# Reordering the last two batches of a fused cross-attention and FFN kernel: one store, two projections and the vector queue

**Profile.** One profiled execution on the slowest core, in us unless ns is written; L12 is line 12 of the kernel. 1 busy time (PEld: TensorE's weight loads), 2 busy tenths in 40 slices (PEclk: granted clock), 3 DMA queues, 4 the chain that ended last, 5 costly groups with the idle time before them and its releaser, 6 DMA issues.

```text
span 190.8 us, 3743 instructions
## 1 busy us (share of the span) xinstructions
PE 165.2 (87%) x1216; PEld 92.9 (49%) x1216; DVE 139.2 (73%) x297; ACT 127.2 (67%) x223; POOL 99.6 (52%) x138
## 2 busy tenths in 40 slices
PE   7988899766999999999999999999998699599450
PEld 2454433443258445745673566357535552388230
DVE  3467679899299829994999499559966965336974
ACT  2027559875777699869967995896398666513651
POOL 1736053904775766588468926490777232506410
PEclk9999999999999999999999999999999999969955
DMA  5878960011511250127013601331133025200054
GB/s 154 240 208 253 385 196 3 0 21 40 139 45 34 49 150 9 34 69 240 9 43 102 197 14 41 124 113 21 38 114 123 8 45 153 86 3 2 0 182 148
DMA packets 17955, 18.29 MB, mean 96 GB/s; under 512 B 4496, under 2 KB 14224, under 8 KB 17936
## 3 DMA queue, kind: packets, MB, share of 16 engines
q1 hardware_dynamic: 17936, 18.05, 32.4%
HBM read 11.56 MB, written 4.42 MB: 84 GB/s over the span
## 4 chain that ended last, share of the span: by engine, by line
PE 46%; ACT 24%; issue 16%; DVE 9%; POOL 2%; DMA 1%; SPq 0%; ACTq 0%; POOLq 0%; DVEq 0%
ACT probs L570 7%; PE den_ps L1226 5%; PE pv_ps L1226 5%; PE front_ps L1110 5%; PE score L1295 4%; PE score L1167 4%; ACT u L535 4%; ACT u L613 3%; PE rear_ps L1247 2%; PE front_ps L1093 2%; PE score L1136 2%; ACT weighed L603 2%; PE score L1165 2%; ACT q_hi L565 2%; PE front_ps L1271 2%
## 5 line engine op out<-in xcount | busy, mean ns | idle before, releaser
L837 DVE TENSOR_REDUCE negmax<-score 128x16 f32<-128x1024 f32 x32 | 38.1, 1219 | 19.9 <-PE score L1142 19.9
L570 ACT ACTIVATE probs<-score 128x1024 f32<-128x1024 f32 x32 | 30.9, 1017 | 12.8 <-PE score L1170 12.8
L444 POOL TENSOR_TENSOR x_all<-x_all,bo_tg 128x1024 f32<-128x1024 f32 x8 | 19.2, 2404 | 24.4 <-DVE rden_rows L861 24.4
L434 POOL TENSOR_TENSOR att<-rden_wide,pv 128x512 f32<-128x512 f32 x14 | 17.6, 1276 | 9.1 <-DMA rden_wide<-rden_scratch 8.9
L1142 PE MATMUL score<-k_hi,q_hi 64*128 64x256 f32 x128 | 18.7, 370 | 0.0
L1167 PE MATMUL score<-qf,k_pairs 32*128 32x512 f32 x128 | 18.2, 640 | 0.0
L407 POOL TENSOR_SCALAR mbias<-mask_ti 128x512 bf16<-128x512 int32 x8 | 15.6, 1948 | 3.4 <-PE score L1170 2.8
L1185 PE MATMUL pv_ps<-probs,v_ones 64*32 64x512 f32 x112 | 15.2, 601 | 0.5 <-ACT weighed L603 0.5
L1136 PE MATMUL score<-cb,mbias 64*128 64x512 bf16 x64 | 12.5, 384 | 3.4 <-ACT probs L570 2.8
L1185 PE MATMUL den_ps<-probs,v_ones 64*32 64x512 f32 x112 | 15.2, 601 | 0.0
L527 ACT ACTIVATE z<-x_all,minus_mean,rstd 128x256 f32<-128x256 f32 x28 | 14.5, 592 | 0.0
(11 more groups left out here) (180 smaller groups left out, 383.5 us busy)
## 6 DMA issues: line engine op xcount, KB each, us to landing
rden_wide<-rden_scratch SPq DMA_DIRECT2D x14, 256.0 KB
out_dram<-x_all SPq DMA_DIRECT2D x6, 512.0 KB, 3.1
x_all<-in_x_dram SPq DMA_DIRECT2D x1, 2560.0 KB, 15.7
mask_ti<-in_mask_t_dram SPq DMA_DIRECT2D x16, 128.0 KB, 4.7
pv<-weighed SPq DMA_DIRECT2D x56, 32.0 KB, 2.0
x_all<-in_x_dram SPq DMA_DIRECT2D x2, 512.0 KB, 6.8
out_dram<-x_all SPq DMA_DIRECT2D x4, 256.0 KB, 2.1
x_all<-in_x_dram SPq DMA_DIRECT2D x2, 256.0 KB, 2.8
```

Of the source, the lines that this page charges most:

```text
L434: pool.tensor_tensor(att[:, m], rden_wide[:, m], pv[r % 2][:, m], ALU.mult).then_inc(att_ready, 1)
L444: pool.tensor_tensor(x_all[:, f], x_all[:, f], bo_tg[:].unsqueeze(1).broadcast_to((P, TILES, D)), ALU.add).then_inc(xres_ready, 1)
L570: nc.scalar.activation(probs[:, 2 * g:2 * g + 2], score[g % 2][:, :].rearrange("p (a s) -> p a s", a=2), ACT.Exp, scale=float(DK) ** -0.5) ...
L837: nc.vector.tensor_reduce(negmax[:, n], score[n % 2][:, :].rearrange("p (h j) -> p h j", h=H), AX_X, ALU.max, negate=True).then_inc(max_do ...
```

**Timings so far.**

| | before |
|---|---|
| median of 3 runs | 192.66 us (192.63 to 193.37) |
| the profiled execution | 192.55 us, span 190.8 us |
| busy over the span: tensor, vector, scalar, GpSimd | 87%, 73%, 67%, 52% |
| 160 to 164 us: tensor engine busy, granted clock | 3.74 of 4.00 us, 1.00 |
| 164 to 166.5 us: the same | 0.50 of 2.50 us, 1.00 |
| 166.5 to 170 us: the same | 3.44 of 3.50 us, 0.61 |
| 185 to 190.8 us: the same | 1.03 of 5.80 us, 0.50 |

**Reference program.**

```python
z = layernorm(x)
q, k, v = z @ Wq.T + bq, ctx @ Wq.T + bq, ctx @ Wq.T + bq         # 16 heads
p = softmax(where(mask == 0, -1e9, q @ k.T / sqrt(16)))
x = x + tanh(g_xattn) * ((p @ v) @ Wo.T + bo)
u = layernorm(x)
x = x + tanh(g_ffn) * (fp8(u / s_in) @ fp8(W / s_k) * (s_in * s_k) + bias)
```

**Change tried.** For batch 6 the DMA queue issues the first four merges ahead of the store of the reciprocals, as all earlier batches do already. On the scalar engine two casts of the FFN's operand (`u_quantise`) move ahead of copies. On the tensor engine batch 6's first projection goes behind the last transpose of the reciprocals and behind batch 5's first FFN half, and the last projection of batch 7 goes behind a transpose of batch 6. On the vector engine both products of the last batch stand ahead of the residuals, and outputs stand between residuals.

```diff
                 move_denominators(c, 0)
                 move_denominators(c, 1)
-                if c < B - 2:
-                    merge_values(c, 0)
-                    store_reciprocals(c)
-                else:
-                    store_reciprocals(c)
-                    merge_values(c, 0)
+                merge_values(c, 0)
+                store_reciprocals(c)
                 merge_values(c, 1)
                 spread_reciprocals(c)
...
             last_block_values()
+            u_quantise(t)
             weighed_copy(c, 1, 0)
             weighed_copy(c, 1, 1)
-            u_quantise(t)
...
             last_pv_copy()
+            u_quantise(t)
             last_spread_reciprocals(1)
-            u_quantise(t)
             y_scale(t, 0)
+            y_scale(t, 1)
             late_second_norm(0)
-            y_scale(t, 1)
             late_second_norm(1)
...
             last_attend(0)
+            last_attend(1)
+            add_bias(t, 0)
             late_residual(0, 0)
-            last_attend(1)
             late_norm_stats(0, 0)
-            add_bias(t, 0)
             late_residual(0, 1)
             late_norm_stats(0, 1)
+            output(t, 0)
             add_bias(t, 1)
-            output(t, 0)
             late_residual(1, 0)
             late_norm_stats(1, 0)
+            output(t, 1)
             late_residual(1, 1)
             late_norm_stats(1, 1)
-            output(t, 1)
             last_second_norm(0)
+            late_add_bias(0, 0)
+            late_output(0, 0)
             last_second_norm(1)
-            for n in range(2):
-                for h in range(2):
-                    late_add_bias(n, h)
-                    late_output(n, h)
+            late_add_bias(0, 1)
+            late_output(0, 1)
+            for h in range(2):
+                late_add_bias(1, h)
+                late_output(1, h)
...
             last_den_transpose(1)
             last_rden_transpose(0)
+            ffn(t, 0)
+            last_rden_transpose(1)
             late_out_project(0, 0)
-            last_rden_transpose(1)
-            ffn(t, 0)
             late_out_project(0, 1)
             ffn(t, 1)
             late_out_project(1, 0)
+            late_u_transpose(0, 0)
             late_out_project(1, 1)
-            late_u_transpose(0, 0)
             late_u_transpose(0, 1)
```

**Outcome.** New time over old: 0.963, so faster.

The changed kernel takes 185.72 us (median, 185.15 to 186.09) where the kernel before takes 192.87 us beside it (192.63 to 193.37): a ratio of 0.963, 95% interval 0.9600 to 0.9661, 7.15 us faster. Single runs of the kernel before lie between 190.03 and 193.75 us over all jobs, which the last two experiments look into. Ratios and their intervals are formed from fast runs alone, so they need not equal the quotient of the medians, which take in all runs. The two profiled executions have spans of 190.8 and 183.6 us, 7.2 us apart, so they can be compared piece by piece.

What follows compares the result with a forecast made beforehand. The end was taken as bound by a chain through batch 6's reciprocals, projection and the late batches' residuals, statistics and FFN halves; 1.4, 1.2 and about 1.6 us, less some tenths, gave 4.0 us of gain: 188.6 us, range 187.0 to 191.0.

Steps and rivals of the forecast that it cites:

- The mechanism around the first late projection: Batch 6's reciprocal chain: four merges fill the DMA queue's gap, product ends earlier, projection starts 1.4 us earlier at full clock.
- the remaining terms: Up to the last residual: 1.4 us from projection start, 1.2 from clock, 1.6 from second product, less some tenths for outputs.
- The spread is issued 1.9 us earlier and the projection starts 1.4 us earlier.: Batch 6's reciprocals: spread issued near 156.1 instead of 158.03 us, first projection starting near 165.1 instead of 166.56.
- those transposes 0.7 us forward: Last batch: a cast ahead of the copies brings its scores about 0.7 us forward, its last transpose ending near 165.1 us.
- The full clock gives 1.2 us.: Batch 6's first projection: 3.10 us at the fallen clock, expected at full clock without the 2.06 us wait, 1.2 us won.
- The reason given: Tensor engine ahead of the first projection: an FFN half and transposes fill the 2.06 us wait, so the clock stays full.
- Moving the second product out from between residual and statistics gives 1.6 us; batch 5's outputs cost some tenths.: Vector engine: second product no longer between first residual and its statistics, about 1.6 us won; outputs ahead of residuals cost tenths.
- The tail at half clock stays as it is.: End of the kernel, behind the last residual: still at half clock, no gain counted.
- The outputs between the two last normalisations: Tail: batch 6's outputs there cost little, as the tensor engine does an FFN half before needing the second normalisation.

Runs made afterwards that it cites:

- the last two experiments: Kernel before and changed kernel each run again with nothing edited: 193.11 us (ratio 1.0113 to the same program beside it) and 186.31 us (0.976 of the kernel before).

**Why the prediction named the right mechanism and too small a gain.**

The forecast was 188.6 us, 187.0 to 191.0; the kernel took 185.72, 7.15 us less than before. The mechanism around the first late projection held; what failed is that nothing was put down for the tail. In the pair of profiled executions, counted from the first gather of batch 6's denominators, the changed kernel takes 39.08 us in place of 45.15. These 6.07 us are 1.55 ahead of the first late projection, 3.03 from there to the last residual, 1.42 from there to the last output, and 0.07 behind it. The other 1.13 us of the 7.2 between the spans had been won before any moved instruction ran. Without them the time would be about 186.8 us (an estimate, 192.87 less 6.07), still below the range. Beside the 4.0 us of the forecast stand 1.42 from the tail, these 1.13, and some 0.65 by which the remaining terms were too small.

The main cause is that the tensor engine no longer stands idle ahead of batch 6's first projection, which multiplies by `att`, the product of batch 6's values and reciprocals. Four merges now fill the DMA queue's wait for the reciprocals, and `att` starts 16.2 to 17.1 us after the gather in four traces with the merges ahead of the store, 18.4 to 19.1 us in four with the store first. The engine then has no wait behind which its clock is low: 1.95 us for the projection in place of 3.10. In the traces this move alone, put into the old kernel, is worth 2.85 us; taken out of the new one it costs 3.58. The remainder is the order of the late instructions and the clock in the tail.

Point by point:

- *The spread is issued 1.9 us earlier and the projection starts 1.4 us earlier.* Right: 3.00 us in the traces less the 1.13 of the start is 1.87 for the spread, and 1.55 for the projection. As forecast, the last batch's transposes then set that start, not `att`: in three traces with the new order of the tensor engine and the merges first, the projection starts 19.36 us after the gather, though `att` starts after 16.18, 16.36 and 16.77. The forecast had those transposes 0.7 us forward; the copy that feeds the last of them starts 18.19 us after the gather in place of 18.85, and whether the moved cast alone does that was not tested.
- *The full clock gives 1.2 us.* Right in kind, a little small. With the old order kept and the waits filled with matmuls that nothing reads, the stretch to the last residual shrank by 1.38 us. The reason given, that an FFN half and transposes fill the wait, is not what counts: with them ahead of the projection but the store back first, the engine still waited 1.87 us and the projection took 3.50; with the merges first and nothing else moved, it waited 0.82 and the projection took 1.99.
- *Moving the second product out from between residual and statistics gives 1.6 us; batch 5's outputs cost some tenths.* The sum came out, by luck. The order gave 1.65 us beyond the clock (10.57 us to the last residual with the old order and filled waits, 8.92 in the changed kernel), but only 0.48 of it goes when the vector order, the second product with it, is put back. In the traces the tensor order shows beside it: the second projection starts 1.79 us after the first in place of 2.71, because a transpose and an FFN half no longer stand between them. The new tensor and scalar orders were not run alone. The tenths of cost did not come: the last output of batch 5 ends at 172.76 us, and the projection that the last residual needs ends then too.
- *The tail at half clock stays as it is.* This is the step that failed. The tail was put at no gain and gave 1.42 us (9.00 to 7.58 from the last residual to the last output; 1.22 between the second traces). In the old kernel the engine stood 1.72 us before batch 7's first late transpose, and ran the rest of the tail at the lower level, 1.2 GHz (granted clock 0.50): 1.03 us for an FFN half. In the changed kernel it stands 0.76 us there, and the two halves behind take 0.61 and 0.69. With the old order kept and the wait filled with matmuls that nothing reads, both halves take 0.61 and the tail 0.94 us less; the other 0.48 is left for the order. With the vector order alone put back into the changed kernel, batch 5's last output stands ahead of the normalisation again, the wait is 1.19 us, the second half takes 1.03, and the tail 0.63 us more. The prediction took the clock of the tail as fixed, though the wait that lowered it was one that the new vector order shortens. The outputs between the two last normalisations did cost little, as forecast: the second normalisation ends at 177.01 us, the FFN half ahead of its transpose at 177.08.
- *Nothing ahead of the change was in the sum.* Rightly, but it shows in the measurement: 24 warm-up matmuls took 8.15 us in the one trace and 7.01 in the other, in the same code. Over eight traces the block takes 6.65 to 8.30 us.

The lines of the failed step, in the kernel before and then in the changed one, are a transpose and the two FFN halves behind it:

```profile
181.63 0.61 PE L1279 MATMUL score<-cb,z 128*128 128x128 bf16 x4 [1.72 <-DVE z L926]
...
183.02 1.03 PE L1289 MATMUL rear_ps<-wf_q,last_u 128*128 128x256 bf16 x4 [0.78 <-ACT last_u L632]
...
185.26 1.03 PE L1289 MATMUL score<-wf_q,last_u 128*128 128x256 bf16 x4 [0.78 <-ACT last_u L632]
```

```profile
175.29 0.40 PE L1278 MATMUL score<-cb,z 128*128 128x128 bf16 x4 [0.76 <-DVE z L922]
...
176.47 0.61 PE L1288 MATMUL rear_ps<-wf_q,last_u 128*128 128x256 bf16 x4 [0.78 <-ACT last_u L628]
...
178.24 0.69 PE L1288 MATMUL score<-wf_q,last_u 128*128 128x256 bf16 x4 [0.78 <-ACT last_u L628]
```

On the start and on the filled waits the Trainium skill, "TensorE: Matmul & The Clock Gate", Part 1, says that the number of slow matmuls at a kernel's start differs between runs of one kernel, and that the throttled clock is the default which activity lifts. The traces agree with the first by the length of the warm-up block (8.15 and 7.28 us in two traces of the kernel before, 7.01 and 7.53 in two of the changed one), though the granted clock in the profile's rows is 1.00 over all four starts. The filled waits agree with the second (1.99 us for the projection in place of 3.10).

What stays open is how large the gain is on average. The kernel before has given medians of 192.87, 193.22 and 191.15 us beside other kernels, and 193.11 as a program of its own in the last of these jobs; the changed one 185.72 and 186.31. That makes the gain 4.8 or 6.8 us in the last job and 7.15 in the first. From the gather on, a second trace of each kernel gives 7.16 us in place of 6.07: the old kernel waited longer ahead of the first projection and lost more to the clock behind the wait (3.78 us for that projection), so the price of the wait varies. Its runs of 190.03 to 191.15 us had a granted clock of 0.971 to 0.981 over the whole span, and most of its runs above 192.4 us 0.958 to 0.963. No trace was taken of the shorter ones, and where in the span their clock fell less is not shown.

**What to carry to other kernels.**

Ask of every idle stretch on the tensor engine what it costs behind itself: here a wait of 2.06 us cost another 1.4 at the lower clock, and one of 1.72 us in the tail cost 0.9. Both half-clock stretches at the end of the old kernel came from the wait ahead of them, since filling the waits brought the clock back, so ask of a change that shortens a wait what it does to everything behind. When two traces are compared, count from the last event that lies ahead of the change.

**What was not expected of the hardware.**

- One program, run under two names in one job, had medians of 193.11 and 191.15 us, with a ratio of 1.0113 (1.0054 to 1.0173). A difference of 1% between such kernels needs a trace.
- In two of the eight traces the clock also fell far from the change. The stretch from 30 to 60 us of the changed kernel with the store put back shows it (granted clock 0.94); in the changed kernel itself the same stretch is at 1.00:

```profile
30.00:60.00 30.00, 25.34 (x208) 13.14 (x207) 24.44 (x44) 22.47 (x41) 14.90 (x15) 0.94 0.16 40
```
